# Channel mix with routing: the router's deviation made between GpSimd's sends, its normalization moved to ScalarE, logits ahead of the x part, a shorter ranking chain

## Chip, cores and metric

One core of one Trainium2 chip runs the whole program. The metric is the device time of one execution in microseconds (us); the time before is the median of three runs.

## What is computed

A batch of 16 sequences of 512 tokens with 128 channels goes through five blocks, each added to a residual: an RWKV-like time mix and channel mix, a mixture of experts (8 experts, the best 2 for each token), a linear attention, and the same experts again. What the change touches is the end of the channel mix and the routing that prepares the rows for the experts:

```python
def _channel_mix_block(x, time_mix, combined_mix, Fk, Fv, Fr):
    xm = _mix(x, time_mix, combined_mix)
    k = jnp.square(jax.nn.relu(xm @ Fk.T))
    kv = k @ Fv.T
    return jax.nn.sigmoid(xm @ Fr.T) * kv
...
x = x + _L0_attn_a_ref(_layernorm(x, axis=-1), ...)
x = x + _L0_ffn_ref(_layernorm(x, axis=-1), ...)
...
probs = jax.nn.softmax(jnp.einsum('bsd,ed->bse', x, router_w), axis=-1)
token_probs, probs_idx = jax.lax.top_k(probs, K)
```

So after the channel mix each token's row is normalized, multiplied with the router's 8 columns, ranked (first and second largest logit, ties to the lower index), given a slot in each of its two experts' lists, and its normalized row (132 floats: 128 channels, token number, first expert, two gates) is written to those two slots in DRAM.

## The kernel before

The program runs stage after stage: time mix, channel mix with routing, experts, attention with routing, experts. Within the channel mix and the attention every engine runs its own program over the 16 sequences, written by `pipelined` (a list of parts with lags): in step s an engine runs each part, in the order of the list, for sequence s minus the part's lag. All waits are on semaphores that count finished sequences. So the order of the work on an engine is the order of the list, and a part that waits holds up all that stands behind it, the next step's parts too.

A sequence is four tiles of 128 tokens (`T4` = 4). The parts of the channel mix that matter here, with their lags:

- **GpSimd** (POOL in the profile): `route.send` (5), eight indirect DMAs, one for each tile and each of a token's two slots (line 667); `route.rstd` (3), one power of four columns that turns the router's variance into 1/deviation (line 658); `rstd` (0), the same for the channel mix's own normalization, and the product with minus the mean (lines 441 and 443).
- **VectorE** (DVE): `route.place` (5), which makes the gates and slot lists (lines 758 to 768), `mix` (2), `route.rank` (4) (lines 722 to 741), `update` (3), the gate, the x part and the residual (lines 488 to 493), `route.stats` (3) (lines 680 to 690), `stats` and `aggregate` (0) and `route.normalize` (3), which writes the router's normalized rows (line 699). The send reads what `place` and `normalize` wrote.
- **ScalarE** (ACT): `route.exps` (5) (line 785), `affine` (2), `route.copy` (4) (line 777), `gate` (3) (the tanh, line 537), `normalize` (1) (line 509), and two halves of `relu` (2).
- **TensorE** (PE): `route.count` (5), `down` (3) in two halves (line 572), `route.transpose` (4) (line 794), `gate_and_x` (3): the gate's matmuls (line 578) and the copy of x into a PSUM bank (line 580), with one semaphore step `out_done` behind both; `route.logits` (4) (line 804), `up` (2) (line 563), `transpose` (1).

The buffers of normalized rows and of slot lists exist twice, for even and odd sequences. Before `route.normalize` writes the rows of sequence i it waits until all eight sends of sequence i-2 have landed, which GpSimd issues in this same step (lag 5 against lag 3):

```python
def part(i, b, h):
    dve.wait_ge(self.rstd_ready, i + 1)
    if past(h, 1):
        dve.wait_ge(self.sent[b], h * (T4 * 2 * 16))
```

`rank` is a chain of 13 instructions of which each waits for the one before (`done`), with four more beside them: it copies the logits out of PSUM, takes the largest, marks where it stands, multiplies by index minus 8 and takes the least (the first index), and does the same again with the largest masked. ScalarE's exponentials wait for the eighth link's follower (`d_ready`). The attention stage uses the same `Route`, with its own order (lags 6 to 8), and ScalarE there has the exponentials of the router (7) between the GELUs (4) and the softplus of q and k (`log1p`, 4); its next part is the copy of the next sequence out of PSUM (line 1233).

Of the kernel before, what the change touches and what calls it, by code (L numbers as in the profile page):

```python
# [8 lines left out]
ALU = mybir.AluOpType  # L9
# [8 lines left out]
E = 8  # L18
# [380 lines left out]
def channel_mix(nc, m, XP, xs, res):  # L399

    ctx, sb, sem = phase(nc, "cmix")
    with ctx:
# [33 lines left out]
        def _(pool):  # L436
# [8 lines left out]
            pipelined(pool, SEQS, (5, route.send(pool)), (3, route.rstd(pool)), (0, rstd))  # L445
# [3 lines left out]
        def _(dve):  # L449
# [36 lines left out]
            def update(i, b, h):  # L486
                dve.wait_ge(tanh_ready, i + 1)
                dve.scalar_tensor_tensor(u[:], th[:], 1.0, psKV[:], ALU.add, ALU.mult).then_inc(gated, 1)
# [8 lines left out]
                      (3, update), (3, route.stats(dve)), (0, stats), (0, aggregate), (3, route.normalize(dve)))  # L497
# [3 lines left out]
        def _(act):  # L501
# [10 lines left out]
            def affine(i, b, h):  # L512
                act.wait_ge(transposed, i + 1)
                if past(i, 2):
                    act.wait_ge(out_done, i - 1)
# [4 lines left out]
            def relu(pair):  # L520
                def part(i, b, h):
# [6 lines left out]
                    if past(i, 2):  # L528
                        act.wait_ge(out_done, i - 1)
# [3 lines left out]
            def gate(i, b, h):  # L533
                act.wait_ge(out_done, i + 1)
# [14 lines left out]
        def _(pe):  # L549
# [26 lines left out]
            def gate_and_x(i, b, h):  # L576
                for j in range(T4):
                    pe.matmul(psG[:, j * P:(j + 1) * P], xm[b][:, j * P:(j + 1) * P], WR, start=True, stop=True)
                for j in range(T4):
# [5 lines left out]
                      (3, gate_and_x), (4, route.logits(pe)), (2, up), (1, transpose))  # L585
# [23 lines left out]
class Route:  # L609


    def __init__(self, m, xs, sem, sb, x_updated, psT, psLC):
# [4 lines left out]
        self.rs = [sb(f"r_rstd{b}", [P, T4]) for b in range(2)]  # L617
        self.nt = [sb(f"r_normed{b}", [P, T4, ROWW]) for b in range(2)]
        self.xf = sb("r_x_fm", [P, SEQ])
        self.lg = sb("logits", [P, T4, E])  # L620
        self.lg2 = sb("logits_but_max", [P, T4, E])
        self.mx = sb("max_1_2", [P, 2, T4])
        self.eq = sb("equals", [P, T4, E])
        self.first = sb("first", [P, 2, T4])
# [5 lines left out]
        self.inv = sb("exp_sum_inverse", [P, T4])  # L630
# [17 lines left out]
        self.d_ready, self.exps_done, self.counted = sem("r_less_max_ready"), sem("r_exps_done"), sem("r_counted")  # L648
# [3 lines left out]
    RANK, PLACE = 13, 4  # L652
# [8 lines left out]
    def send(self, pool):  # L661
        def part(i, b, h):
            pool.wait_ge(self.idx_ready, i + 1)
            pool.sem_inc(self.m.carrier, 1)
            for j in range(T4):
# [9 lines left out]
    def stats(self, dve):  # L675
        def part(i, b, h):
# [11 lines left out]
            if past(i, 1):  # L688
                dve.wait_ge(self.rstd_ready, i)
# [13 lines left out]

    def rank(self, dve):

        m, lg, lg2, mx, eq, first, mask, d = self.m, self.lg, self.lg2, self.mx, self.eq, self.first, self.mask, self.d
# [5 lines left out]
        def part(i, b, h):  # L712
# [16 lines left out]
            dve.tensor_copy(self.nt[b][:, :, R_FIRST], first[:, 0, :])  # L729
            tokens = m.const[:, C_TOKEN + i * T4:C_TOKEN + (i + 1) * T4] if isinstance(i, int) else m.const[:, bass.ds(i * T4 + C_TOKEN, T4)]  # L730
            dve.tensor_copy(self.nt[b][:, :, R_TOKEN], tokens)
            done(dve.tensor_tensor(mask[:, 0], im8, over(first[:, 0, :]), ALU.is_equal))

            done(dve.scalar_tensor_tensor(lg2[:], mask[:, 0], -3e38, lg[:], ALU.mult, ALU.add))
            done(dve.tensor_reduce(mx[:, 1, :], lg2[:], AX, ALU.max))
            dve.tensor_tensor(d[:, :, E], mx[:, 1, :], mx[:, 0, :], ALU.subtract).then_inc(self.d_ready, 1)
# [684 lines left out]
```

## Time and profile before

| | |
|---|---|
| Runs | 1652.28, 1652.37, 1655.02 us; median 1652.37 |
| Profiled execution | 1644.81 us, of which the span of the trace is 1643.0 us |
| Busy share of the span | PE 82%, PE weight loads 66%, DVE 67%, ACT 47%, POOL 56% |
| Channel mix with routing | about 205 to 490 us of the span |
| Attention with routing | about 940 to 1236 us of the span |
| Sends of the channel mix (line 667) | 128, from 253.7 us to 486.2 us |

A row of the trace gives the start, the busy time, the engine, line and operation, what it writes and reads, and in brackets how long the engine had been idle before it and what released it. The rows that the prediction uses stand below, after the change.

### The profile page before, as it was taken

How to read it: one execution, taken by the hardware profiler on the slowest of the kernel's cores; microseconds unless marked ns; L12 is line 12 of the kernel's file. 1: busy time of each engine (PE TensorE's matmuls, PEld its weight loads, DVE VectorE, ACT ScalarE, POOL GpSimd, SP SyncE). 2: the span in 40 equal slices, each digit the busy share in tenths (PEclk: the TensorE clock that was granted, in tenths of full speed). 3: DMA queues.
4: the chain of work that ended last, by engine and by line, in shares of the span. 5: the costliest groups of instructions: out<-in, count | busy, mean ns of one | idle time of the engine just before them, and what ended most of it. 6: DMA issues, size and time to landing. Idle time of an engine off the chain costs nothing. (4 is left out here: it accounts for less than half of the span.)

```text
span 1643.0 us, 28591 instructions
## 1 busy us (share of the span) xinstructions
PE 1354.4 (82%) x7752; PEld 1087.6 (66%) x7752; DVE 1101.2 (67%) x3229; ACT 765.9 (47%) x1148; POOL 926.0 (56%) x745
## 2 busy tenths in 40 slices
PE   3566568899828999999993788988847999999994
PEld 1333446677717888888883365655636888888884
DVE  5999847777645667667672368776654767676762
ACT  4565355565404444444441667676504444444441
POOL 3666216666653666666664025655561666666665
PEclk9888789999958999999997799999757999999997
DMA  4000001111135666667663012211135766666663
GB/s 142 1 0 0 1 7 50 57 51 52 55 109 157 144 149 146 138 145 155 138 119 59 19 40 67 63 54 45 55 106 139 155 138 140 149 150 137 145 137 32
DMA packets 135213, 149.63 MB, mean 91 GB/s; under 512 B 25713, under 2 KB 98417, under 8 KB 135154
## 3 DMA queue, kind: packets, MB, share of 16 engines
q1 hardware_dynamic: 81602, 110.00, 22.7%
q0 software_dynamic: 53120, 37.79, 16.3%
q10 hardware_dynamic: 432, 1.15, 0.2%
q8 instruction: 26, 0.43, 0.1%
q14 instruction: 33, 0.27, 0.1%
HBM read 97.86 MB, written 51.00 MB: 91 GB/s over the span
## 5 line engine op out<-in xcount | busy, mean ns | idle before, releaser
L1037 ACT ACTIVATE experts_gelu<-bank,experts_b_bg 128x512 f32<-128x512 f32 x312 | 214.0, 686 | 417.0 <-PE bank L985 414.3
L963 POOL DMA_INDIRECT out<-experts_y_tm,experts_places x156 | 249.1, 1597 | 156.8 <-DVE experts_y_tm L1079 82.5
L963 POOL DMA_INDIRECT residual_rows<-experts_y_tm,experts_places x156 | 248.6, 1594 | 153.9 <-DVE experts_y_tm L1079 77.1
L1008 PEld LDWEIGHTS bank<-experts_w_down,experts_hidden 128*128 128x128 f32 x2496 | 290.5, 192 | 9.8 <-issue 2.7
L1008 PE MATMUL bank<-experts_w_down,experts_hidden 128*128 128x128 f32 x2496 | 291.3, 275 | 1.9 <-issue 1.9
L1066 DVE SCALAR_TENSOR_TENSOR experts_hidden<-bank,experts_b_bg,experts_gelu 128x512 f32<-128x512 f32 x312 | 226.8, 747 | 53.7 <-ACT experts_gelu L1037 49.4
L983 PE MATMUL bank<-experts_x_high,experts_w_up_high 128*128 128x512 f32 x624 | 261.0, 418 | 0.6 <-DVE experts_hidden L1066 0.6
L985 PE MATMUL bank<-experts_x_high,experts_w_up_low 128*128 128x512 f32 x624 | 247.8, 397 | 0.0
L984 PE MATMUL bank<-experts_x_low,experts_w_up_high 128*128 128x512 f32 x624 | 247.7, 397 | 0.0
L667 POOL DMA_INDIRECT expert_rows_in<-cmix_r_normed,cmix_slot_lists x128 | 129.6, 1012 | 72.3 <-issue 36.3
L667 POOL DMA_INDIRECT expert_rows_in<-attn_r_normed,attn_slot_lists x128 | 124.2, 971 | 68.8 <-issue 36.2
L985 PEld LDWEIGHTS bank<-experts_x_high,experts_w_up_low 128*128 128x128 f32 x624 | 117.9, 189 | 28.5
L983 PEld LDWEIGHTS bank<-experts_x_high,experts_w_up_high 128*128 128x128 f32 x624 | 118.5, 190 | 23.1 <-DVE experts_hidden L1066 1.1
L984 PEld LDWEIGHTS bank<-experts_x_low,experts_w_up_high 128*128 128x128 f32 x624 | 118.6, 190 | 21.9
L1074 DVE TENSOR_TENSOR experts_y_biased<-bank,experts_w_down 128x512 f32<-128x512 f32 x78 | 53.9, 692 | 110.1 <-PE bank L1008 110.1
L1027 ACT ACTIVATE experts_w_up_high<-experts_w_up 128x1024 fp32r<-128x1024 f32 x78 | 82.7, 1061 | 50.8 <-DMA experts_w_up<-in_moe_up 49.5
L1055 DVE TENSOR_TENSOR experts_w_up_low<-experts_w_up,experts_w_up_high 128x1024 fp32r<-128x1024 f32 x78 | 94.8, 1215 | 0.0
L1297 PE MATMUL bank<-attn_x_fm,attention_weights 128*128 128x512 f32 x128 | 70.6, 684 | 27.9 <-ACT attn_x_fm L1233 18.8
L977 PE MATMUL bank<-constants,experts_x_tm 128*128 128x128 f32 x312 | 48.6, 280 | 48.4 <-DMA experts_x_tm<-expert_rows_in 45.2
L1048 DVE COPY xperts_token_first_gates<-experts_x_tm 128x16 f32<-128x16 f32 x78 | 13.9, 178 | 98.9 <-ACT experts_x_high L1021 98.9
L977 PEld LDWEIGHTS bank<-constants,experts_x_tm 128*128 128x128 f32 x312 | 39.8, 144 | 59.5 <-DMA experts_x_tm<-expert_rows_in 49.4
L1297 PEld LDWEIGHTS bank<-attn_x_fm,attention_weights 128*128 128x128 f32 x128 | 24.5, 215 | 75.0 <-ACT attn_hidden_qk L1250 29.5
(287 smaller groups left out, 2525.4 us busy)
## 6 DMA issues: line engine op xcount, KB each, us to landing
experts_w_up<-in_moe_up SPq DMA_DIRECT2D x78, 512.0 KB, 4.1
experts_w_down<-in_moe_down SPq DMA_DIRECT2D x78, 320.0 KB, 3.0
experts_x_tm<-expert_rows_in SPq DMA_DIRECT2D x78, 264.0 KB, 4.1
expert_rows_in<-filler_rows SPq DMA_DIRECT2D x18, 264.0 KB, 2.4
residual<-in_x SPq DMA_DIRECT2D x16, 256.0 KB, 2.8
residual_rows<-residual SPq DMA_DIRECT2D x16, 256.0 KB, 2.3
residual<-residual_rows SPq DMA_DIRECT2D x16, 256.0 KB, 3.0
out<-residual SPq DMA_DIRECT2D x16, 256.0 KB, 2.3
```

Of the source, the lines that this page charges most:

```text
L667: pool.indirect_dma_start(self.xs, bass.IndirectOffsetOnAxis(ap=self.idx[b][:, k, j:j + 1], axis=0), self.nt[b][:, j, :], None).then_inc(s ...
L963: pool.indirect_dma_start(res, bass.IndirectOffsetOnAxis(ap=ids[b][:, j:j + 1], axis=0), yt[b][:, j, :], None, compute_op=ALU.add).then_in ...
L977: last = pe.transpose(psT[:, j * P:(j + 1) * P], xt[b][:, j, 0:P], m.ident)
L983: pe.matmul(out, lh, rh, start=True, stop=False)
L984: pe.matmul(out, lh, rl, start=False, stop=False)
L985: return pe.matmul(out, ll, rh, start=False, stop=True)
L1008: last = pe.matmul(psY[b][:, j * P:(j + 1) * P], hd[b][:, c, j * P:(j + 1) * P], wd[b][:, c * P:(c + 1) * P], start=c == 0, stop=c == HID - 1)
L1027: act.activation(wh[b][:], w[b][:], ACT.Copy).then_inc(wh_ready, 1)
L1037: act.activation(gl[c % 2][:], psG[c % 2][:], ACT.Gelu, bias=bu[b][:, HID + c:HID + c + 1]).then_inc(gelu_done, 1)
L1055: dve.tensor_tensor(wl[b][:], w[b][:], wh[b][:], ALU.subtract).then_inc(wl_ready, 1)
L1066: dve.scalar_tensor_tensor(hd[b][:, c, :], psU[c % 2][:], bu[b][:, c:c + 1], gl[c % 2][:], ALU.add, ALU.mult).then_inc(h_ready, 1)
L1297: pe.matmul(psH[c % 2][:], w, xf[b][:], start=True, stop=True).then_inc(up_done, 1)
```

## The change

Five things change in the channel mix, and two in the code shared with the attention.

1. GpSimd sends the first three tiles (six DMAs), then makes the router's deviation and (new) its product with minus the mean, then the channel mix's own deviation and product, and then sends the fourth tile (two DMAs).
2. The router's normalization leaves VectorE. `normalize_shifted` is the last part of ScalarE's step: four activations (Identity with a scale and a bias by partition) instead of VectorE's four. It waits for the same landed sends. VectorE's `route.stats` makes minus the mean in one more small instruction.
3. TensorE's `gate_and_x` is taken apart: gate, then the router's logits, then the x part; `out_done` counts twice for a sequence.
4. The ranking reads the logits in PSUM directly, works with logits less the largest, merges two steps, and writes the first index straight into the row buffer: 13 instructions with 12 chained instead of 17 with 13. The attention has this too.
5. The exponentials wait for the seventh link of the chain; `place` writes the first gate straight into the row buffer, without a copy. The attention has these too.

```diff
-            pipelined(pool, SEQS, (5, route.send(pool)), (3, route.rstd(pool)), (0, rstd))
+            pipelined(pool, SEQS, (5, route.send(pool, (0, 1, 2))), (3, route.rstd_and_shift(pool)), (0, rstd),
+                      (5, route.send(pool, (3,))))
...
             def update(i, b, h):
                 dve.wait_ge(tanh_ready, i + 1)
+                dve.wait_ge(out_done, i * 2 + 2)
...
-                      (3, update), (3, route.stats(dve)), (0, stats), (0, aggregate), (3, route.normalize(dve)))
+                      (3, update), (3, route.stats(dve, shift=True)), (0, stats), (0, aggregate))
...
             pipelined(act, SEQS, (5, route.exps(act)), (2, affine), (4, route.copy(act)), (3, gate), (1, normalize),
-                      (2, relu((0, 1))), (2, relu((2, 3))))
+                      (2, relu((0, 1))), (2, relu((2, 3))), (3, route.normalize_shifted(act)))
...
-                      (3, gate_and_x), (4, route.logits(pe)), (2, up), (1, transpose))
+                      (3, gate), (4, route.logits(pe)), (3, carry_x), (2, up), (1, transpose))
...
+    def rstd_and_shift(self, pool):
+        def part(i, b, h):
+            pool.wait_ge(self.var_ready, i + 1)
+            pool.tensor_tensor(self.rs[b][:], self.rv[:], self.m.half[:], ALU.pow).then_inc(self.rstd_ready, 1)
+            pool.wait_ge(self.rstd_ready, i * 2 + 1)
+            pool.tensor_tensor(self.nb[b][:], self.nm[:], self.rs[b][:], ALU.mult).then_inc(self.rstd_ready, 1)
+        return part
...
+    def normalize_shifted(self, act):
+        def part(i, b, h):
+            act.wait_ge(self.rstd_ready, i * 2 + 2)
+            if past(h, 1):
+                act.wait_ge(self.sent[b], h * (T4 * 2 * 16))
+            for j in range(T4):
+                last = act.activation(self.nt[b][:, j, 0:P], self.m.X[:, i * T4 + j, :], ACT.Identity,
+                                      bias=self.nb[b][:, j:j + 1], scale=self.rs[b][:, j:j + 1])
+            last.then_inc(self.normed, 1)
+        return part
...
-            done(dve.tensor_copy(lg[:], self.psL))
-            done(dve.tensor_reduce(mx[:, 0, :], lg[:], AX, ALU.max))
-            dve.tensor_tensor(d[:, :, 0:E], lg[:], over(mx[:, 0, :]), ALU.subtract)
-            done(dve.tensor_tensor(eq[:], lg[:], over(mx[:, 0, :]), ALU.is_equal))
-            done(dve.tensor_tensor(eq[:], eq[:], im8, ALU.mult))
-            done(dve.tensor_reduce(first[:, 0, :], eq[:], AX, ALU.min))
+            first = self.nt[b][:, :, R_FIRST]
+            done(dve.tensor_reduce(mx[:], self.psL, AX, ALU.max))
+            done(dve.tensor_tensor(d[:, :, 0:E], self.psL, over(mx[:]), ALU.subtract))
+            done(dve.scalar_tensor_tensor(eq[:], d[:, :, 0:E], 0.0, im8, ALU.is_equal, ALU.mult))
+            done(dve.tensor_reduce(first, eq[:], AX, ALU.min))
...
-            act.wait_ge(self.d_ready, i + 1)
-            if past(i, 1):
-                act.wait_ge(self.step, i * self.STEPS)
+            act.wait_ge(self.step, i * self.STEPS + 7)
```

How the instructions move, on GpSimd first, in the channel mix's last two steps before its loop (`cmix_r_rstd` is the router's 1/deviation, `cmix_rstd` the channel mix's own, `expert_rows_in` the rows in DRAM). Before:

```order
L667 DMA expert_rows_in<-cmix_r_normed,cmix_slot_lists 70144x132 x8
L658 TENSOR_TENSOR cmix_r_rstd<-cmix_r_var_eps,minus_half 128x4
L441 TENSOR_TENSOR cmix_rstd<-cmix_var_eps,minus_half 128x4
L443 TENSOR_TENSOR cmix_minus_mean_rstd<-cmix_minus_mean,cmix_rstd 128x4
L667 DMA expert_rows_in<-cmix_r_normed,cmix_slot_lists 70144x132 x8
```

With the change:

```order
L680 DMA expert_rows_in<-cmix_r_normed,cmix_slot_lists 70144x132 x6
L669 TENSOR_TENSOR cmix_r_rstd<-cmix_r_var_eps,minus_half 128x4
L671 TENSOR_TENSOR cmix_r_minus_mean_rstd<-cmix_r_minus_mean,cmix_r_rstd 128x4
L441 TENSOR_TENSOR cmix_rstd<-cmix_var_eps,minus_half 128x4
L443 TENSOR_TENSOR cmix_minus_mean_rstd<-cmix_minus_mean,cmix_rstd 128x4
L680 DMA expert_rows_in<-cmix_r_normed,cmix_slot_lists 70144x132 x8
```

The second group of eight is the two sends that remained of one step and the six of the next: both deviations and both products now stand ahead of a step's last two sends.

On ScalarE, the end of one step and the start of the next, just ahead of the loop (`cmix_k_fm` is the squared ReLU, `cmix_exps` the router's exponentials). Before:

```order
L526 ACTIVATE cmix_relu<-bank 128x512 x2
L530 ACTIVATE cmix_k_fm<-cmix_relu 128x1024
L785 ACTIVATE cmix_exps<-cmix_less_max 128x36
L516 ACTIVATE cmix_x_fm<-bank,vectors 128x512
L517 ACTIVATE cmix_x_mixed<-bank,cmix_coefficients 128x512
L777 ACTIVATE cmix_r_x_fm<-bank 128x512
```

With the change:

```order
L528 ACTIVATE cmix_relu<-bank 128x512 x2
L532 ACTIVATE cmix_k_fm<-cmix_relu 128x1024
L725 ACTIVATE cmix_r_normed<-residual,cmix_r_minus_mean_rstd,cmix_r_rstd 128x128 x4
L806 ACTIVATE cmix_exps<-cmix_less_max 128x36
L518 ACTIVATE cmix_x_fm<-bank,vectors 128x512
L519 ACTIVATE cmix_x_mixed<-bank,cmix_coefficients 128x512
L799 ACTIVATE cmix_r_x_fm<-bank 128x512
```

The router's normalization now stands between the last squared ReLU of one step and the exponentials of the next.

## Rows read from the trace of the kernel before

**Rows 1.** Busy time and granted clock by stretch: most of the channel mix.

```profile
254.00:450.00 196.00, 170.23 (x1083) 136.50 (x1084) 145.21 (x668) 107.31 (x189) 132.64 (x139) 0.96 0.17 54
```

**Rows 2.** Who waited for whom: total us, times, longest.

```profile
POOL expert_rows_in L667 <- DVE cmix_slot_lists L768: 36.0, 15, 3.6
...
ACT attn_exps L785 <- DVE attn_less_max L736: 27.7, 10, 4.2
...
ACT L785 <- DVE attn_less_max L736: 23.6, 6, 4.2
...
DVE cmix_r_normed L699 <- DMA expert_rows_in<-cmix_r_normed,cmix_slot_lists: 20.0, 12, 3.3
```

**Rows 3.** Timeline of POOL over one step: start us, busy us, instruction, idle before.

```profile
345.06 1.53 POOL L667 DMA_INDIRECT expert_rows_in<-cmix_r_normed,cmix_slot_lists  x1 [1.99 <-DVE cmix_slot_lists L768]
...
353.21 0.96 POOL L667 DMA_INDIRECT expert_rows_in<-cmix_r_normed,cmix_slot_lists  x1 [0.30 <-issue]
354.47 0.96 POOL L667 DMA_INDIRECT expert_rows_in<-cmix_r_normed,cmix_slot_lists  x1 [0.30 <-issue]
355.46 1.04 POOL L658 TENSOR_TENSOR cmix_r_rstd<-cmix_r_var_eps,minus_half 128x4 f32<-128x4 f32 x1
356.49 1.11 POOL L441 TENSOR_TENSOR cmix_rstd<-cmix_var_eps,minus_half 128x4 f32<-128x4 f32 x1
357.68 0.20 POOL L443 TENSOR_TENSOR cmix_minus_mean_rstd<-cmix_minus_mean,cmix_rstd 128x4 f32<-128x4 f32 x1
360.26 1.03 POOL L667 DMA_INDIRECT expert_rows_in<-cmix_r_normed,cmix_slot_lists  x1 [2.38 <-DVE cmix_slot_lists L768]
```

**Rows 4.** Timeline of DVE in the same step and the next.

```profile
356.97 1.11 DVE L699 TENSOR_SCALAR cmix_r_normed<-residual,cmix_r_mean_var,cmix_r_rstd 128x128 f32 x4 [1.56 <-DMA expert_rows_in<-cmix_r_normed,cmix_slot_lists]
357.99 0.18 DVE L758 TENSOR_REDUCE cmix_exp_sum<-cmix_exps 128x4 f32<-128x32 f32 x1
...
359.25 0.17 DVE L768 CAST cmix_slot_lists<-cmix_slots_float 128x8 uint32<-128x8 f32 x1
...
363.11 0.19 DVE L722 COPY cmix_logits<-bank 128x32 f32<-128x32 f32 x1 [2.13 <-PE bank L804]
...
372.06 1.11 DVE L699 TENSOR_SCALAR cmix_r_normed<-residual,cmix_r_mean_var,cmix_r_rstd 128x128 f32 x4
...
376.50 0.19 DVE L722 COPY cmix_logits<-bank 128x32 f32<-128x32 f32 x1 [0.65 <-PE bank L804]
```

**Rows 5.** Timeline of POOL: first send of the first sequence and of the fifteenth.

```profile
253.70 1.52 POOL L667 DMA_INDIRECT expert_rows_in<-cmix_r_normed,cmix_slot_lists  x1 [1.85 <-DVE cmix_slot_lists L768]
...
464.81 1.03 POOL L667 DMA_INDIRECT expert_rows_in<-cmix_r_normed,cmix_slot_lists  x1 [3.55 <-DVE cmix_slot_lists L768]
```

**Rows 6.** Timeline of ACT: the channel mix's normalization, four activations.

```profile
346.01 1.64 ACT L509 ACTIVATE cmix_normed<-after_time_mix,cmix_minus_mean_rstd,cmix_rstd 128x128 f32 x4
```

**Rows 7.** Timeline of PE: gate and logits at either clock.

```profile
358.94 1.91 PE L578 MATMUL bank<-mix_weights,cmix_x_mixed 128*128 128x128 f32 x8
...
362.11 0.96 PE L804 MATMUL bank<-router_weights,cmix_r_x_fm 128*128 128x8 f32 x8
...
373.72 1.06 PE L578 MATMUL bank<-mix_weights,cmix_x_mixed 128*128 128x128 f32 x8
...
462.80 1.11 PE L794 MATMUL bank<-constants,cmix_r_normed 128*128 128x128 f32 x4 [5.29 <-DVE cmix_r_normed L699]
464.60 1.87 PE L804 MATMUL bank<-router_weights,cmix_r_x_fm 128*128 128x8 f32 x8 [0.69 <-ACT cmix_r_x_fm L777]
```

**Rows 8.** Timeline of DVE in the attention: the first two instructions of a ranking.

```profile
1151.94 0.19 DVE L722 COPY attn_logits<-bank 128x32 f32<-128x32 f32 x1 [4.05 <-PE bank L804]
1152.17 0.19 DVE L723 TENSOR_REDUCE attn_max<-attn_logits 128x4 f32<-128x32 f32 x1
```

**Rows 9.** Timeline of ACT in the attention: exponentials, and the copy after the softplus.

```profile
1154.31 0.23 ACT L785 ACTIVATE attn_exps<-attn_less_max 128x36 f32<-128x36 f32 x1 [2.53 <-DVE attn_less_max L736]
...
1158.93 1.04 ACT L1233 ACTIVATE attn_x_fm<-bank 128x512 f32<-128x512 f32 x1
```

More of the change, by code:

```diff
@@ L514, in affine @@
                 if past(i, 2):
-                    act.wait_ge(out_done, i - 1)
+                    act.wait_ge(out_done, (i - 1) * 2)
                 act.activation(xf[b][:, 1:SEQ + 1], psT[:], ACT.Identity, bias=m.col(B2), scale=m.col(G2))
@@ L533, in gate @@
             def gate(i, b, h):
-                act.wait_ge(out_done, i + 1)
+                act.wait_ge(out_done, i * 2 + 1)
                 if past(i, 1):
@@ L574, in down, with gate, carry_x @@
                 return part
-            def gate_and_x(i, b, h):
+            def gate(i, b, h):
                 for j in range(T4):
-                    pe.matmul(psG[:, j * P:(j + 1) * P], xm[b][:, j * P:(j + 1) * P], WR, start=True, stop=True)
+                    last = pe.matmul(psG[:, j * P:(j + 1) * P], xm[b][:, j * P:(j + 1) * P], WR, start=True, stop=True)
+                last.then_inc(out_done, 1)
+            def carry_x(i, b, h):
                 for j in range(T4):
@@ L617, in __init__ @@
         self.rs = [sb(f"r_rstd{b}", [P, T4]) for b in range(2)]
+        self.nm = sb("r_minus_mean", [P, T4])
+        self.nb = [sb(f"r_minus_mean_rstd{b}", [P, T4]) for b in range(2)]
         self.nt = [sb(f"r_normed{b}", [P, T4, ROWW]) for b in range(2)]
         self.xf = sb("r_x_fm", [P, SEQ])
-        self.lg = sb("logits", [P, T4, E])
-        self.lg2 = sb("logits_but_max", [P, T4, E])
-        self.mx = sb("max_1_2", [P, 2, T4])
+        self.mx = sb("max", [P, T4])
+        self.d2 = sb("less_max_but_first", [P, T4, E])
         self.eq = sb("equals", [P, T4, E])
-        self.first = sb("first", [P, 2, T4])
+        self.second = sb("second", [P, T4])
         self.mask = sb("masks", [P, 2, T4, E])
@@ L647, in __init__ @@
         self.step = sem("r_step")
-        self.d_ready, self.exps_done, self.counted = sem("r_less_max_ready"), sem("r_exps_done"), sem("r_counted")
+        self.exps_done, self.counted = sem("r_exps_done"), sem("r_counted")
         self.idx_ready, self.rows_ready, self.filled = sem("r_idx_ready"), sem("r_rows_ready"), sem("r_filled")
         self.sent = [sem(f"r_sent{b}") for b in range(2)]
-    RANK, PLACE = 13, 4
+    RANK, PLACE = 12, 4
     STEPS = RANK + PLACE
@@ L659, in rstd, with send @@
         return part
-    def send(self, pool):
+    def rstd_and_shift(self, pool):
[5 more added lines that the diff above has]
+        return part
+    def send(self, pool, js=range(T4)):
         def part(i, b, h):
@@ L664, in part @@
             pool.sem_inc(self.m.carrier, 1)
-            for j in range(T4):
+            for j in js:
                 for k in range(2):
@@ L673, in all_sent, with stats @@
             pool.wait_ge(self.sent[b], SEQS // 2 * T4 * 2 * 16)
-    def stats(self, dve):
+    def stats(self, dve, shift=False):
         def part(i, b, h):
@@ L688, in part @@
             if past(i, 1):
-                dve.wait_ge(self.rstd_ready, i)
+                dve.wait_ge(self.rstd_ready, i * 2 if shift else i)
+            if shift:
+                dve.tensor_scalar(self.nm[:], self.mv[b][:, :, 0], -1.0, None, ALU.mult)
             dve.tensor_scalar(self.rv[:], self.mv[b][:, :, 1], 1.0, LN_EPS, ALU.mult, ALU.add).then_inc(self.var_ready, 1)
@@ L702, in normalize @@
         return part
+    def normalize_shifted(self, act):
[8 more added lines that the diff above has]
+        return part
     def rank(self, dve):
-        m, lg, lg2, mx, eq, first, mask, d = self.m, self.lg, self.lg2, self.mx, self.eq, self.first, self.mask, self.d
+        m, mx, d2, eq, second, mask, d = self.m, self.mx, self.d2, self.eq, self.second, self.mask, self.d
         im8 = m.const[:, C_IM8:C_IM8 + E].unsqueeze(1).to_broadcast([P, T4, E])
@@ L755, in done @@
                 dve.wait_ge(self.step, i * self.STEPS + n[0])
+            gate = self.nt[b][:, :, R_GATE]
             dve.wait_ge(self.exps_done, i + 1)
             done(dve.tensor_reduce(self.ssum[:], self.ex[:, :, 0:E], AX, ALU.add))
-            done(dve.reciprocal(self.inv[:], self.ssum[:]))
-            dve.tensor_copy(self.nt[b][:, :, R_GATE], self.inv[:])
-            dve.tensor_tensor(self.nt[b][:, :, R_GATE + 1], self.ex[:, :, E], self.inv[:], ALU.mult)
+            done(dve.reciprocal(gate, self.ssum[:]))
+            dve.tensor_tensor(self.nt[b][:, :, R_GATE + 1], self.ex[:, :, E], gate, ALU.mult)
             dve.wait_ge(self.counted, i + 1)
```

17 lines of the change are left out of this document (7 added, 10 removed).

## The prediction

> **What bounds the kernel now.** The change lies in the channel mix with its routing and, through the shared ranking, in the attention's. So I read the table of stretches first, then who waited for whom, then the timelines of one step, engine by engine. In the channel mix TensorE has 170 us of work in 196 us, at nearly full clock (0.96), and VectorE has 145 [rows 1]. Neither is full, so a chain of waits between engines sets the pace. It shows in two waits: GpSimd waits for the slot lists in 15 of 16 steps, and VectorE's normalization waits in 12 steps for a landing of the sends [rows 2].
>
> The timelines close the ring. GpSimd starts the first send of a step at 345.06, the others follow 1.26 us apart (353.21 to 354.47), and the eighth starts at 354.47 [rows 3]. VectorE's normalization starts at 356.97, when it has landed, 2.50 us later; the slot lists' part starts at 357.99, its last instruction ends at 359.42 [rows 4], and the next first send starts at 360.26, 0.84 later [rows 3]. So the ring is 9.41 + 2.50 + 1.02 + 1.43 + 0.84 = 15.20 us. From the first send of the first sequence to that of the fifteenth there are 211.1 us for 14 steps, 15.08 each [rows 5]: this ring holds in nearly every step. Both deviations lie beside the landing: GpSimd makes the router's at 355.46 to 356.50 and the other by 357.88 [rows 3], in time that the ring doesn't count.
>
> **The change on this ring, in the channel mix.** ScalarE's normalization of sequence i still waits until all sends of sequence i-2 have landed, and these are still issued in the same step. What has changed is what stands in the ring.
>
> - *Deviations ahead of the last two sends.* The router's takes 1.03 us to the next start; the other with its product takes 356.49 to 357.88, 1.39 us [rows 3]. The router's has a product of its own now, so I take 1.39 for each: 2.78 us that lay beside the landing and now delay it. The seventh send then begins after one gap of issue (0.30, rows 3), while eight sends in a row have their gaps counted already. With six sends' time 10.40 - 2 x 1.26 = 7.88, the eighth send starts 7.88 + 2.78 + 0.30 + 1.26 = 12.22 us behind the first, where it was 9.41: **+2.81**. If the seventh pays the 0.84 of a send that had waited, it is 0.54 more; I take 0.30, since its lists have long been ready, and keep 0.84 for the range.
> - *Normalization on ScalarE.* The nearest row is ScalarE's other normalization, the same four 128x128 activations with scale and bias: 1.64 us to the last end [rows 6], against 1.02 on VectorE: **+0.62**.
> - *Exponentials behind it.* They are next in ScalarE's program, and the slot lists' part waits for them. One takes 0.23 us in the attention [rows 9]; the same instruction: **+0.25** with its semaphore. Before, they were done long ahead.
> - *A copy less in the slot lists' part*: about **-0.08** of its 1.43.
>
> Sum for a full step: +3.60, a ring of 15.20 + 3.60 = 18.8 us. The intervals that start at the steps with both deviations are 11 (steps 5 to 15); in the next three only the router's is left, so +3.60 - 1.39 = +2.21; the last interval has neither, and GpSimd itself bounds it as before. That is 11 x 3.60 + 3 x 2.21 = **+46.2 us**.
>
> *What the faster VectorE gives there.* It loses 1.02 of normalization and some 0.55 of ranking, a copy and gains 0.08. In the new ring it would idle some seven us a step, so these 1.6 us are worth nothing, nor are the early logits: what hides them is the ring itself. The x part behind the logits is waited for only by the update, after the ranking; +0.
>
> *A second ring.* Normalized rows go through transposes and logits to the ranking, update and statistics, to the deviations and back to the last two sends. Its terms: 1.64; from VectorE's end of normalization (373.17) to the next ranking (376.50) 3.3; from a ranking's start (363.11) to the end of the other statistics (372.06) 8.95 [rows 4], less 0.55, plus 0.08; the last deviation and product 1.39, 0.30, 1.26, 2.50. Sum 18.9: the same as the first, so neither hides the other, and whatever delays TensorE adds at once. TensorE's transposes will come behind an idle time of some five us. Behind 5.29 us without work its transposes took 1.11 and the logits 1.87 us, at the lower level of 1.2 GHz, against 0.96 for the logits at 2.4 GHz, and the gate takes 1.91 against 1.06 [rows 7]. All low, the three make 4.9 instead of 3.3, a ring of 20.5. I take a quarter of this, 0.4 x 11 = **+4**, since the clock came back within a few us in most steps before (0.96 in the mean, rows 1), and keep all of it for the range. Channel mix: +50.
>
> The Trainium skill ("TensorE: Matmul & The Clock Gate", section "HAM oscillation — how this bites in real kernels") speaks against a change that opens gaps: waits between bursts of matmuls put the array back to its low clock each time, and the next burst begins slow. By that rule the low clock would stand in each step, and the sum would be that of the second rival below.
>
> **The attention.** There ScalarE waits for the ranking in all 16 steps (10 and 6 times, 51.3 us, rows 2), with the exponentials ahead of the softplus in its queue. In a step the ranking starts at 1151.94 and the exponentials at 1154.31, 2.37 later, and the next sequence's copy starts at 1158.93, at once behind the softplus, with no wait in brackets [rows 8, 9]. So the ranking's first part is on the attention's ring. Now it is seven links of 0.22 (the first's 0.23, rows 8), a small instruction of 0.08 beside them, and a semaphore: 1.7. It saves 0.6 us. The copy follows the softplus without a wait in 10 of the 12 steps that have both; 10 x 0.57 = -5.7. Nothing else there changes place. **-6**, between 0 (TensorE's clock or transposes take over) and -10 (all 16 steps).
>
> **Sum**: +50 - 6 = +44. Against the profiled execution (1644.8, of which 1643.0 is span) that is 1689; the median of the runs stands 7.5 us above it, and I forecast by the median: 1652.4 + 44 = **1696 us**.
>
> **Rivals.**
>
> - *Slower, less.* The seventh and eighth sends' landing is shorter, or ScalarE's wait ends sooner, and a deviation hides after all (one of the two, 1.39, and 0.3): ring +1.9, 14 x 1.9 - 6 = +21, 1673. For it: the first steps of a loop differ from each other. Against: all instructions of GpSimd are in order, and the ring's terms are each a row.
> - *Slower, more: the low clock.* A ring of 20.5: +5.3 x 11, and three steps at +3.9, is +70, less 6: 1716. It decides where TensorE's idle time before the transposes leaves it low until the logits are done. For it the transposes and logits of 462.80 [rows 7]; against it the recovery within a step in rows 7: gate low at 358.94, logits at 362.11 full.
> - *Faster.* VectorE's load is the true bound and the landing only follows it: the normalization at 372.06 started without a wait [rows 4]. Then a step loses up to 1.02 + 0.55 on VectorE, and GpSimd becomes the bound, with eight sends (10.40), two deviations with products (2.78), and 0.84 for the lists: 14.0 instead of 15.08, 14 x -1.06 = -15, less 6: 1631. It decides if the wait for the sends is met by those of an earlier step. Against it: 12 waits for the landing in rows 2, and the wait names sequence i-2.
> - *No change*: TensorE is the bound anyway, at 170 of 196 us [rows 1], and takes no notice. Then VectorE would not wait for landings. 1652, less the attention's gain.
>
> **Chances.** Forecast 0.72, less slow 0.07, low clock 0.13, faster 0.05, no change 0.03. The forecast's own bounds are the attention's 0 and -10, the seventh send's 0.54 x 14 = 7.6, and the second ring at full clock or half of its loss (-4 to +5): 1687 to 1710. To leave out at most 2 in 10 the range goes a little further to either side, 1683 to 1716. Runs of this kernel tell about 0.2%, 3 us, from no change: faster 0.05, same 0.02, slower 0.93.
>
> **What would show it.** The first sends of the channel mix 18 to 19.5 us apart; ScalarE idle some seven us before each normalization of the router, released by the DMA; GpSimd's two powers between the sixth and the seventh send; VectorE waiting for the exponentials; TensorE's transposes behind five us of idle time, with a mean clock below 0.96 in the stage. In the attention the exponentials 1.7 us behind the ranking's start, and sends some 0.4 us closer. It would be wrong if the first sends stay 15 us apart, if ScalarE doesn't wait for the landing, or if the attention's steps don't shorten.

## The result and the profile after

The changed kernel takes 1711.99 us (median of four runs, 1699.6 to 1716.54), against a median of 1652.32 us for the kernel before. The ratio on record is 1.0393, with a 95% interval of 1.0345 to 1.0442; applied to the 1652.4 us of the forecast it gives 1717 us. The two medians by themselves are 59.7 us apart, a ratio of 1.036. So the loss is 60 to 65 us where 44 were forecast, and by the ratio the time lies just outside the range, which ended at 1716. The prediction named the direction and the place, at 1696 us. The profiled execution has a span of 1709.5 us, 66.5 more than before (1643.0). It divides like this, by the first and last send of each routing stage:

| Stretch | before, us | after, us | difference |
|---|---|---|---|
| to the last send of the channel mix | 486.20 | 546.80 | +60.6 |
| from there to the attention's first send | 488.4 | 487.0 | -1.4 |
| attention, first to last send | 255.8 | 266.5 | +10.7 |
| from there to the end | 412.6 | 409.3 | -3.4 |

One step of the channel mix on GpSimd, in the timeline after the change (start us, busy us, instruction, idle before):

```profile
372.57 0.96 POOL L680 DMA_INDIRECT expert_rows_in<-cmix_r_normed,cmix_slot_lists  x1 [5.46 <-DVE cmix_slot_lists L790]
...
378.89 0.95 POOL L680 DMA_INDIRECT expert_rows_in<-cmix_r_normed,cmix_slot_lists  x1 [0.30 <-issue]
381.70 1.04 POOL L669 TENSOR_TENSOR cmix_r_rstd<-cmix_r_var_eps,minus_half 128x4 f32<-128x4 f32 x1 [1.85 <-DVE cmix_r_var_eps L705]
382.81 0.20 POOL L671 TENSOR_TENSOR cmix_r_minus_mean_rstd<-cmix_r_minus_mean,cmix_r_rstd 128x4 f32<-128x4 f32 x1
383.26 1.01 POOL L441 TENSOR_TENSOR cmix_rstd<-cmix_var_eps,minus_half 128x4 f32<-128x4 f32 x1 [0.25 <-DVE cmix_var_eps L477]
384.35 0.20 POOL L443 TENSOR_TENSOR cmix_minus_mean_rstd<-cmix_minus_mean,cmix_rstd 128x4 f32<-128x4 f32 x1
385.11 1.03 POOL L680 DMA_INDIRECT expert_rows_in<-cmix_r_normed,cmix_slot_lists  x1 [0.56 <-issue]
386.44 0.96 POOL L680 DMA_INDIRECT expert_rows_in<-cmix_r_normed,cmix_slot_lists  x1 [0.30 <-issue]
392.83 0.96 POOL L680 DMA_INDIRECT expert_rows_in<-cmix_r_normed,cmix_slot_lists  x1 [5.43 <-DVE cmix_slot_lists L790]
```

The step takes 20.26 us (372.57 to 392.83), where [rows 3] had 15.20. Both deviations stand in it now, and there is a wait that wasn't forecast in number: 1.85 us for VectorE's variance ahead of the router's. ScalarE and VectorE in the same step, from their timelines:

```profile
388.84 1.65 ACT L725 ACTIVATE cmix_r_normed<-residual,cmix_r_minus_mean_rstd,cmix_r_rstd 128x128 f32 x4 [6.30 <-DMA expert_rows_in<-cmix_r_normed,cmix_slot_lists]
390.39 0.22 ACT L806 ACTIVATE cmix_exps<-cmix_less_max 128x36 f32<-128x36 f32 x1
```

```profile
374.53 0.19 DVE L749 TENSOR_REDUCE cmix_max<-bank 128x4 f32<-128x32 f32 x1 [1.23 <-PE bank L825]
...
381.44 0.17 DVE L705 TENSOR_SCALAR cmix_r_var_eps<-cmix_r_mean_var 128x4 f32<-128x4 f32 x1
...
383.02 0.17 DVE L477 TENSOR_SCALAR cmix_var_eps<-cmix_mean_var 128x4 f32<-128x4 f32 x1
390.64 0.19 DVE L781 TENSOR_REDUCE cmix_exp_sum<-cmix_exps 128x4 f32<-128x32 f32 x1 [7.46 <-ACT cmix_exps L806]
...
391.84 0.17 DVE L790 CAST cmix_slot_lists<-cmix_slots_float 128x8 uint32<-128x8 f32 x1
...
394.72 0.19 DVE L749 TENSOR_REDUCE cmix_max<-bank 128x4 f32<-128x32 f32 x1 [1.17 <-PE bank L825]
```

The first ring closes as forecast: the eighth send starts at 386.44, has landed 2.40 us later (388.84), ScalarE normalizes, the exponentials follow at once, VectorE has waited 7.46 us for them, and the lists let GpSimd send again. Without GpSimd's two waits it would be 20.26 - 1.85 - 0.25 = 18.2 us. The second ring is what holds the step, and GpSimd's two waits are its mark. In the forecast's own terms: from the ranking's start (374.53) to the end of VectorE's last variance (383.19) 8.66 us, where 8.48 were forecast; from there over the deviation, its product and two sends to the landing (388.84) 5.65, forecast 5.45; and from ScalarE's start of the normalization to the next ranking (394.72) 5.88, forecast 4.94 at the full clock. That is 20.19 in all. TensorE in that last part:

```profile
390.62 0.86 PE L815 MATMUL bank<-constants,cmix_r_normed 128*128 128x128 f32 x4 [4.11 <-ACT cmix_r_normed L725]
391.26 1.92 PE L580 MATMUL bank<-mix_weights,cmix_x_mixed 128*128 128x128 f32 x8
392.97 1.71 PE L825 MATMUL bank<-router_weights,cmix_r_x_fm 128*128 128x8 f32 x8
```

The gate takes 1.92 us behind 4.11 us of idle time, the low level's 1.91 of [rows 7], and the logits behind it 1.71. The mean granted clock of the stage fell from 0.96 to 0.83, as the table of stretches shows (its columns are busy us and instructions of PE, PE's loads, DVE, ACT, POOL, then clock, DMA share, GB/s):

```profile
254.00:450.00 196.00, 150.23 (x813) 121.33 (x812) 96.38 (x438) 95.97 (x179) 101.07 (x120) 0.83 0.13 41
```

### The profile page after: what moved, and what is told of

Read it like the earlier page. It is cut to its first block and busy times, and to the rows that moved or that the text cites. A ratio compares the mean times of both kernels' runs of the same rounds, so it can differ in the third digit from the quotient of the medians.

```text
span 1709.5 us, 28498 instructions
## 1 busy us (share of the span) xinstructions
PE 1391.7 (81%) x7752; PEld 1119.3 (65%) x7752; DVE 1070.6 (63%) x3021; ACT 794.0 (46%) x1212; POOL 923.0 (54%) x761
## 5 line engine op out<-in xcount | busy, mean ns | idle before, releaser
L680 POOL DMA_INDIRECT expert_rows_in<-cmix_r_normed,cmix_slot_lists x128 | 125.2, 978 | 118.3 <-DVE cmix_slot_lists L790 78.7
L565 PE MATMUL bank<-cmix_x_mixed,mix_weights 128*128 128x512 f32 x128 | 71.5, 704 | 3.2 <-DVE cmix_x_mixed L484 3.1
```

The source lines that it names most:

```text
L680: pool.indirect_dma_start(self.xs, bass.IndirectOffsetOnAxis(ap=self.idx[b][:, k, j:j + 1], axis=0), self.nt[b][:, j, :], None).then_inc(s ...
```

## The experiments

Two theories. **A**: the deviations ahead of the last two sends lengthen what lies between a send and its landing, which ties the steps, and TensorE's low clock behind the idle time adds its part. **B**: ScalarE's queue, with the exponentials behind the router's normalization, is what costs. The ratio of each run is to the kernel before on the same chip. Lengths of a step and of the stage are from each run's profile.

**e1: all eight sends ahead of the deviations again.**

```diff
-            pipelined(pool, SEQS, (5, route.send(pool, (0, 1, 2))), (3, route.rstd_and_shift(pool)), (0, rstd),
-                      (5, route.send(pool, (3,))))
+            pipelined(pool, SEQS, (5, route.send(pool)), (3, route.rstd_and_shift(pool)), (0, rstd))
```

> The changed kernel with one thing undone: GpSimd issues all eight sends of a step before the deviations. Theory A (the two deviations and products, put ahead of the last two sends, lengthen the ring of sends and landing, and the long idle time that follows puts TensorE at its low clock in the second ring): the first sends of the channel mix come 15.9 to 16.6 us apart instead of 19.5, the stage ends some 45 us sooner than in the changed kernel, time about 1665 to 1672 us. Theory B (the normalization in ScalarE's queue, with the exponentials behind it, is what costs): still 19 us or more apart, 1700 us or more.

Measured: 1652.24 us, ratio 1.0055 (1.0030 to 1.0080). First sends are 15.4 us apart in most steps, the stage's last send is at 489.25 us, 57.6 us sooner than in the changed kernel. Theory A; the time came out lower than it expected. Two timelines, POOL's and ACT's, show why a step costs only 0.3 us more than before and not 0.9:

```profile
344.64 1.03 POOL L679 DMA_INDIRECT expert_rows_in<-cmix_r_normed,cmix_slot_lists  x1 [2.98 <-DVE cmix_slot_lists L789]
...
353.54 0.96 POOL L679 DMA_INDIRECT expert_rows_in<-cmix_r_normed,cmix_slot_lists  x1 [0.30 <-issue]
354.53 1.04 POOL L668 TENSOR_TENSOR cmix_r_rstd<-cmix_r_var_eps,minus_half 128x4 f32<-128x4 f32 x1
355.64 0.20 POOL L670 TENSOR_TENSOR cmix_r_minus_mean_rstd<-cmix_r_minus_mean,cmix_r_rstd 128x4 f32<-128x4 f32 x1
```

```profile
356.06 1.65 ACT L724 ACTIVATE cmix_r_normed<-residual,cmix_r_minus_mean_rstd,cmix_r_rstd 128x128 f32 x4 [4.02 <-POOL cmix_r_minus_mean_rstd L670]
```

The step's first send takes 1.03 us and not the 1.53 of [rows 3], so the eighth starts 8.90 us behind the first, where it was 9.41; why it is shorter isn't shown. The deviation and its product are back beside the landing and are done at 355.84; ScalarE starts at 356.06, so the landing was there by then too.

**e2: the kernel before with the split of the sends alone.**

```diff
-            pipelined(pool, SEQS, (5, route.send(pool)), (3, route.rstd(pool)), (0, rstd))
+            pipelined(pool, SEQS, (5, route.send(pool, (0, 1, 2))), (3, route.rstd(pool)), (0, rstd),
+                      (5, route.send(pool, (3,))))
```

> The kernel before with one part of the change alone: the sends of the fourth tile behind both deviations; VectorE still normalizes, old ranking, no product for the router. Theory A: first sends 17.6 to 19 us apart (15.08 before, plus 1.03 + 1.39 + 0.3 us in the ring, more if TensorE's clock falls), time 1690 to 1705 us. Theory B: 15 to 15.5 us apart, within 6 us of the kernel before.

Measured: 1718.13 us, ratio 1.0456 (1.0438 to 1.0474). First sends are 20.3 to 21.0 us apart through the middle of the stage, its last send is at 552.98 us, the clock of 254 to 450 us is 0.84. That is more than the whole change costs, and beyond theory A's number: the split alone brings the long steps and the low clock, with VectorE's normalization and the old ranking. As the cause of the loss theory B is gone (what ScalarE's order is worth once the sends are whole again, e8 shows).

**e3: TensorE kept busy ahead of the router's transposes in the channel mix.**

```diff
+            def warm(i, b, h):
+                for j in range(4):
+                    pe.matmul(m.banks[6][:], m.ident, m.zeros[:], start=True, stop=True)
...
-            pipelined(pe, SEQS, (5, route.count(pe)), (3, down((0, 1))), (3, down((2, 3))), (4, route.transpose(pe)),
+            pipelined(pe, SEQS, (5, route.count(pe)), (3, down((0, 1))), (3, down((2, 3))), (3, warm), (4, route.transpose(pe)),
```

> The changed kernel with four extra 128x512 matmuls of zeros (some 3.4 us a step) on TensorE ahead of the router's transposes in the channel mix, in the time in which it sits idle; their results are overwritten unread. If the low clock behind the idle time costs the part that the ring's sum does not explain: mean granted clock of the stage back above 0.9, first sends 18.3 to 18.9 us apart where they were 19.5 in the mean and 20.3 in the middle, 15 to 20 us sooner. If the clock plays no part: unchanged or slower.

Measured: 1710.4 us, ratio 1.0424 (1.0401 to 1.0447): the time didn't fall. The clock of the stretch from 254 to 450 us rose to 0.97, and its steps fell to 18.7 to 20.4 us, half of them 19.2 to 19.4 (mean of ten 19.4, against 20.2 in the changed kernel). But the first send came at 259.3 us instead of 252.5 and the first interval is 22.0 us instead of 18.8, some 10 us in the stage's first steps, which took the gain back (the last send is at 547.23, as in the changed kernel). These steps are late because TensorE has no idle time there yet: in three of them the extra matmuls, 3.6 us each time, simply stand ahead of TensorE's next work, which then starts without a wait. In the second of them the router's transposes start at 244.74, where the changed kernel has them at 237.91. The timeline of PE:

```profile
241.31 3.60 PE L591 MATMUL bank<-zeros,constants 128*128 128x512 f32 x8
244.74 0.60 PE L819 MATMUL bank<-constants,cmix_r_normed 128*128 128x128 f32 x4
```

One step in the middle, POOL and then PE:

```profile
377.80 0.96 POOL L684 DMA_INDIRECT expert_rows_in<-cmix_r_normed,cmix_slot_lists  x1 [5.44 <-DVE cmix_slot_lists L794]
...
385.88 1.04 POOL L673 TENSOR_TENSOR cmix_r_rstd<-cmix_r_var_eps,minus_half 128x4 f32<-128x4 f32 x1 [0.81 <-DVE cmix_r_var_eps L709]
...
397.01 0.96 POOL L684 DMA_INDIRECT expert_rows_in<-cmix_r_normed,cmix_slot_lists  x1 [5.43 <-DVE cmix_slot_lists L794]
```

```profile
389.01 3.60 PE L591 MATMUL bank<-zeros,constants 128*128 128x512 f32 x8
394.79 0.65 PE L819 MATMUL bank<-constants,cmix_r_normed 128*128 128x128 f32 x4 [2.18 <-ACT cmix_r_normed L729]
395.28 1.05 PE L580 MATMUL bank<-mix_weights,cmix_x_mixed 128*128 128x128 f32 x8
396.73 1.05 PE L829 MATMUL bank<-router_weights,cmix_r_x_fm 128*128 128x8 f32 x8 [0.39 <-ACT cmix_r_x_fm L803]
```

With gate and logits at the full clock (1.05 each) the step is 19.21 us and the wait for the variance 0.81. The time from ScalarE's normalization to the next ranking is 4.80 us in this step, and 4.7 to 4.8 in nine of eleven, where the changed kernel has 5.4 to 6.1 in ten of eleven; the ring's other two parts are within 0.1 us of the changed kernel's. So of the changed kernel's 20.26 some 1.1 us a step are the clock. The other 19.2 stand against the 18.9 that the second ring was forecast at.

**e4: four buffers for the router's rows and lists.** With four, the normalization waits for sends of two steps earlier. The edit's core, with r the sequence's number modulo four and hr its quotient:

```diff
+    head = (lag_max + unroll + 1) // unroll * unroll
...
-            if past(h, 1):
-                act.wait_ge(self.sent[b], h * (T4 * 2 * 16))
+            if past(hr, 1):
+                act.wait_ge(self.sent[r], hr * (T4 * 2 * 16))
```

> The changed kernel with four buffers instead of two for the router's normalized rows and slot lists in the channel mix (its step loop unrolled by four), so that the normalization waits for sends of two steps earlier. Theory A: the wait for the landing goes away, and the place of the deviations among the sends costs nothing; GpSimd's own work bounds a step: 13 to 14.5 us between first sends, time 1640 to 1652 us. Theory B: ScalarE's queue still costs, above 1665 us.

Measured: 1623.73 us, ratio 0.9892 (0.9876 to 0.9909), faster than the kernel before by 1.1%, with everything else of the change in place. The time is below the 1640 to 1652 us expected. First sends are 13.0 to 14.4 us apart (less at the end) and the stage's last is at 462.40 us. ScalarE's timeline names what it waits for now:

```profile
357.48 1.65 ACT L737 ACTIVATE cmix_r_normed<-residual,cmix_r_minus_mean_rstd,cmix_r_rstd 128x128 f32 x4 [2.44 <-POOL cmix_r_minus_mean_rstd L680]
```

The landing is gone from the ring, and the deviation is its releaser: here an early deviation is worth something. Two runs look at that.

**e5: the shorter ranking alone**, the channel mix otherwise as before. Its edit is the change's own, in `rank`, `place` and `exps`.

> The kernel before with the shorter ranking and the copy less in the slot lists' part alone, in both stages that route; all of the channel mix's own order as before. Channel mix: first sends 15.0 us apart as before, since the ring of sends doesn't hold the ranking. Attention: if the ranking's 0.6 us are on its ring, 5 to 8 us less, time about 0.4% less; if TensorE's clock decides there, anything between 10 us less and 10 us more, with the ranking-to-exponentials time shorter by 0.6 us in any case.

Measured: 1639.88 us, ratio 0.9962 (0.9928 to 0.9995). The channel mix is where it was (last send 485.55 against 486.20), the attention 248.9 us from first to last send against 255.8. The profile is of an execution of 1632.7 us, quicker than the median. ScalarE's wait for the ranking, from the list of waits, is 33.2 us where [rows 2] had 27.7 and 23.6:

```profile
ACT attn_exps L801 <- DVE attn_less_max L753: 33.2, 16, 3.6
```

**e6: e5 with four buffers**, deviations behind all eight sends, VectorE normalizes; the edit is e4's.

> The kernel of the run e5 (deviations behind all eight sends, VectorE normalizes) with four buffers for the router's rows and slot lists in the channel mix. The landing is no longer waited for, but the normalization still waits for the router's deviation behind the eighth send: ring 10.4 + 1.04 + 1.03 + 1.4 + 0.84 = 14.7 us, against 15.08 with two buffers and 13.6 for the changed kernel with four (run e4). Time 5 us less than before, 1637 to 1642. If the place of the deviations is of no account once the landing is gone: 13.6 us as in e4, 20 us less than before.

Measured: 1638.82 us, ratio 0.9956 (0.9930 to 0.9982). First sends are 14.5 to 15.1 us apart but for the last two steps, in the mean 14.7, as the sum had it.

**e7: e4 with all eight sends ahead of the deviations**; the edits of e1 and e4 together.

> The changed kernel with four buffers and all eight sends ahead of the deviations (the edits of e1 and e4 together). The ring runs over eight sends, the router's deviation and product, ScalarE's normalization, exponentials, slot lists: 10.4 + 1.4 + 1.64 + 0.25 + 1.4 + 0.84 = 15.9 us between first sends, 2.3 us more than e4: here the split of the sends pays. Time 1650 to 1660. If the split is of no account without the landing: 13.6 us as in e4.

Measured: 1651.05 us, ratio 1.0044 (1.0019 to 1.0068); first sends 15.2 to 15.9 us apart, but for the end, against 13.0 to 14.4 in e4. The same two lines of code that cost 57.6 us of the stage with two buffers save 26.7 us of it with four (last send at 489.12 against 462.40).

**e8: e1 with the exponentials ahead of the router's normalization**, two buffers.

```diff
-            pipelined(act, SEQS, (5, route.exps(act)), (2, affine), (4, route.copy(act)), (3, gate), (1, normalize),
-                      (2, relu((0, 1))), (2, relu((2, 3))), (3, route.normalize_shifted(act)))
+            pipelined(act, SEQS, (2, affine), (4, route.copy(act)), (3, gate), (1, normalize),
+                      (2, relu((0, 1))), (2, relu((2, 3))), (4, route.exps(act)), (3, route.normalize_shifted(act)))
```

> The kernel of e1 (two buffers, eight sends ahead of the deviations) with ScalarE's exponentials taken out from behind the router's normalization: they stand one step earlier, ahead of it (lag 4 instead of 5). The slot lists then no longer wait for the landing; the next sends start while the normalization waits. If that order is what ties the ring of one step: 14.0 to 14.7 us between first sends (15.4 in e1), GpSimd's own work the bound, 10 to 15 us less than e1. If the landing ties the step by itself: 15.4 us.

Measured: 1616.88 us, ratio 0.9824 (0.9784 to 0.9865), faster than both kernels, and more so than expected: 35 us less than e1's median where 10 to 15 were named. First sends are 13.3 to 14.3 us apart until the last steps, the last is at 464.09, 25.2 us sooner than in e1. GpSimd hardly waits any more, in its timeline:

```profile
346.91 1.03 POOL L679 DMA_INDIRECT expert_rows_in<-cmix_r_normed,cmix_slot_lists  x1 [1.03 <-DVE cmix_slot_lists L789]
...
360.38 1.03 POOL L679 DMA_INDIRECT expert_rows_in<-cmix_r_normed,cmix_slot_lists  x1 [0.66 <-issue]
```

The slot lists no longer wait for the landing and the normalization: VectorE makes them from 358.19 to 359.55, and ScalarE, which waited for the landing, is still normalizing until 360.53 when the next first send starts at 360.38. The timelines of DVE and ACT:

```profile
358.19 0.18 DVE L780 TENSOR_REDUCE cmix_exp_sum<-cmix_exps 128x4 f32<-128x32 f32 x1
```

```profile
358.88 1.26 ACT L724 ACTIVATE cmix_r_normed<-residual,cmix_r_minus_mean_rstd,cmix_r_rstd 128x128 f32 x3 [2.62 <-DMA expert_rows_in<-cmix_r_normed,cmix_slot_lists]
```

**e9: the changed kernel with the edit of e8**, the split of the sends left in.

> The changed kernel (deviations ahead of the last two sends, two buffers) with the exponentials moved ahead of the router's normalization as in e8. If the second ring (normalized rows, transposes, logits, ranking, update, statistics, deviations, last two sends, landing) holds the changed kernel by itself: first sends 19 to 20.5 us apart as in the changed kernel, time within 10 us of its 1712. If the ring over exponentials and slot lists is what holds it: 14 to 16 us, below 1650.

Measured: 1696.4 us, ratio 1.0328 (1.0288 to 1.0368); the steps in the middle are 19.2 to 20.6 us and the last send is at 541.33, 5.5 us sooner than in the changed kernel. The first ring is open here, and the second still holds the step. GpSimd's timeline shows the wait in its place:

```profile
400.14 1.04 POOL L669 TENSOR_TENSOR cmix_r_rstd<-cmix_r_var_eps,minus_half 128x4 f32<-128x4 f32 x1 [6.74 <-DVE cmix_r_var_eps L705]
```

**e10: four buffers, split sends and the edit of e8.**

> Four buffers, split sends, and the exponentials ahead of the normalization (e4 with the edit of e8). With no ring left over the landing, GpSimd's own work bounds a step: eight sends and two deviations with products, 13.2 to 13.6 us (13.6 in e4, 13.7 in e8), time within 5 us of e8's 1617. If e4 was held by ScalarE's queue: below 13.2 and up to 8 us less than e8.

Measured: 1625.83 us, ratio 0.9887 (0.9857 to 0.9917), steps of 13.0 to 14.2 us behind the first, last send at 458.25, 4 to 6 us sooner than e4 and e8. The time isn't nearer to e8's, because the attention took 264.9 us here and 255.6 there, with the same code.

**e11 and e12: one extra matmul a step in the attention**, in e8 and in the changed kernel.

```diff
                 for c, w in enumerate((wq1, wk1, wv, wg)):
+                    if c == 2:
+                        pe.matmul(psT[:], m.ident, m.zeros[:], start=True, stop=True)
```

> The kernel of e8 with one extra 128x512 matmul of zeros a step in the attention, between the second and third matmul of the first layer, where TensorE waits 1.26 us for ScalarE. If TensorE's low clock makes the attention's length vary (249 to 266 us between its first and last send with the same code): granted clock of the stage above 0.93 (0.86 to 0.89 without), length 240 to 250 us, time 5 to 12 us less than e8. If the clock plays no part there: 255 us or more, since the added matmul delays TensorE by up to 0.9 us a step.

> The same extra matmul in the changed kernel, whose attention took 266 us. If the low clock was what made it slower there than in the kernel before, in spite of the shorter ranking: 240 to 250 us for the attention, time some 15 us less than the changed kernel's 1712. If something in the changed kernel itself delays the attention: still 260 us or more.

Measured: e11 1618.18 us, ratio 0.9848 (0.9819 to 0.9877), no faster than e8, attention 255.3 us against 255.6; from 970 to 1190 us its clock is 0.89 against 0.86 in e8. e12 1702.6 us, ratio 1.0367 (1.0333 to 1.0401), attention 255.5 us against the changed kernel's 266.5. The table of stretches from the first to the last send of the attention, for the changed kernel, e12, and e3, which is the changed kernel without an extra matmul in the attention:

```profile
1033.78:1300.23 266.45, 228.21 (x1089) 162.31 (x1088) 170.57 (x758) 147.83 (x188) 147.90 (x151) 0.81 0.19 60
```

```profile
1032.97:1288.42 255.45, 222.25 (x1113) 156.30 (x1111) 170.34 (x758) 147.77 (x188) 147.82 (x151) 0.87 0.20 63
```

```profile
1032.66:1288.27 255.61, 216.92 (x1089) 153.79 (x1088) 170.47 (x758) 147.66 (x188) 147.79 (x152) 0.85 0.20 63
```

That the extra matmul pays isn't shown. It raises the clock, but 255.6 us is also what e1, e3, e8 and e9 took without it, and the interval of e12's ratio overlaps that of the changed kernel (from 1.0345). Neither run reached the 240 to 250 us that the theory named. What the table does show is that e3's attention does the same 1089 matmuls as the changed kernel's with 11.3 us less of busy time, at a clock of 0.85 against 0.81, and is 10.8 us shorter.

## Why the prediction was right or wrong

- *The ring of sends, landing, normalization and lists bounds the channel mix before*: shown. Lengthening it alone (e2) puts the stage's last send 66.8 us later and costs 75 us; opening it with the sends whole (e8 against e1) puts the last send 25.2 us sooner.
- *Deviations ahead of the last two sends, +2.81 a step; normalization on ScalarE +0.62; exponentials +0.25*: the mechanism was right. The sum of the first ring came out a little high: it measures 18.2 us without GpSimd's waits, where 18.8 was the sum: six sends took 7.28 us and not 7.88, since the first of a step no longer has the 1.53 us of [rows 3], against 0.26 more at the gap of the seventh; the two deviations with their products took 2.60 and not 2.78.
- *The faster VectorE and the early logits are worth nothing in the new ring*: for VectorE right as to the first ring (it waits 7.46 us a step for the exponentials). The second ring holds the ranking, and there it is worth a few tenths: from the ranking to the last variance 8.7 us in the changed kernel and 9.1 in e2, which has the old one.
- *The second ring, 18.9 us at the full clock*: 19.2 measured with the clock held up (e3).
- *TensorE's low clock in that ring, +4 us for the stage*: this is the first of the two terms that failed. I took a quarter of its 1.6 us a step, arguing that the clock came back within a step before. With 3.6 to 5.4 us of idle time ahead of the transposes (2.7 in one step), the low level stood in ten of eleven: the ring's last part took 5.9 us where 4.94 was forecast and e3 has 4.8, so the clock cost 1.1 us a step and not 0.4. The stage lost 60.6 us where the sum had 50. The forecast's rows held both prices: from the end of VectorE's normalization to the next ranking 3.3 us in one step (373.17 to 376.50), and 5.0 in the step before it (358.08 to 363.11), where the gate ran at the low level. The Trainium skill's rule on gaps between bursts ("TensorE: Matmul & The Clock Gate", section "HAM oscillation — how this bites in real kernels") would have had it so, and the trace agrees: clock 0.83 for the stage against 0.96.
- *The attention, -6 us*: the second term that failed, and by the profiles the larger one, +10.7 where the forecast had -6. The ranking's saving is there, and it works alone (e5: -0.38%, interval -0.72% to -0.05%). But the forecast treated the stage as if its clock stood still. TensorE needed 228.2 us for the same 1089 matmuls there in the changed kernel, 212.3 in the kernel before and 210.0 in e5, at mean clocks of 0.81, 0.87 and 0.88. With the new ranking and no extra matmul the stage's length goes with that clock in every profile: 248.9 us at 0.88 (e5), 255.6 at 0.85 (e1, e3, e8, e9), 260.2 and 260.3 at 0.83 (e4, e7), 264.9 and 265.2 at 0.82 (e10, e6), 266.5 at 0.81. With the old ranking it is 255.8 at 0.87 and, in e2, 266.2 at 0.82. For example the second projection, timeline of PE, after and then before; it is at the low level in 11 of 16 steps after, and in 5 before for at least a part of it:

```profile
1043.06 2.08 PE L1367 MATMUL bank<-attention_weights,attn_out_prime_fm 128*128 128x128 f32 x8
```

```profile
1033.34 1.16 PE L1346 MATMUL bank<-attention_weights,attn_out_prime_fm 128*128 128x128 f32 x8
```

  How much of this the change brings is not shown. Executions of one and the same kernel differ too: of 29 of the kernel before that stand beside e5, the quickest took 1635.76 us at a granted clock of 0.919 and the longest 1658.18 at 0.897, and the profiled execution was 7.6 us quicker than its median. The 10.7 us compare one execution of either kernel.
- *The rival "low clock"*, with 0.13 where the forecast had 0.72, had the ring right (20.5; measured 20.1 to 20.6 in most steps). That its 1716 us is next to 1717 is partly luck: it had +70 for the channel mix, which lost 60.6, and -6 for the attention.

What stays open: why TensorE's clock falls in more of the attention's steps in one execution than in another, which goes with a length of 248.9 to 266.5 us for the same code, and what the early logits are worth by themselves, which no run tried.

## What to carry to other kernels

Before work is moved between the issues of a transfer that somebody waits for, see whether it lay beside the landing: there it was free, and ahead of the last issue it costs its full time in each step. The same edit paid once more buffers had taken the landing out of the ring (e4 against e7), so the buffers come first, or, cheaper, an order in which the next step's inputs aren't queued behind the wait for the landing (e8, 1.8% faster than the kernel before with no added buffer and the rest of the change in place). Where a change opens idle time of several us ahead of TensorE's part of a ring, price that part at the low clock in each step. And compare a stage between two kernels only with its granted clock beside it: here the same code took up to 17 us more at the lower one.

## What the runs showed of the hardware

- A send whose lists had been ready started 0.56 us behind the instruction ahead of it, one that had waited for them 0.82 us behind the lists, and sends in a row 0.30 us behind each other's end.
- The low clock costs small matmuls much too: the gate took 1.92 us against 1.05 in e3, and the logits, eight matmuls with 8 columns each, 1.71 against 1.05.
- The clock fell without a long wait before it: in the changed kernel's attention TensorE waited for nothing longer than 1.26 us between 1016 and 1250 us, and its granted clock was 0.50 from 1043 to 1046 us, from 1060 to 1066 and from 1081 to 1083 all the same.
